# Small rotary attention with four heads at a time in quarters of the array, in place of two in halves

## What was changed

`rotary` and the packed form of `attention` are replaced for this stage by one block, `small_attention`. Its weights, tables and bias are loaded by the experts' block ahead of it, at the end of that block's own loads. Projections go to eight banks; keys, queries and their low and high parts are worked out in halves on VectorE and ScalarE; the values are the turned keys, transposed on TensorE, each head with a column of ones for the denominator. The parts are stacked by fp32r matmuls with a 0/1 matrix (`pick`), four heads in the four quarters of 32 rows: 24 rows of parts and a row for the shift, so the shift needs no matmul of its own. There are 8 periods (four heads, half the queries) of 8 groups (128 keys). In a group TensorE does four score matmuls in row quarters, four maxima units of the period after (one head, 128 queries, 512 keys each, in turn into two banks), one SIDE job at most, and four products with the values in column quarters. VectorE reduces each unit with one instruction of 128 x 512; in the first period, before the loop, it reduces two units with one of 128 x 1024. The output is turned (T), divided by the denominators, turned back (B) and projected (Y).

```diff
-def rotary(nc, held, name, XT, w_dram, tables, scratch, VR, scale):
+def small_attention(nc, held, name, ready, X, XT, ident, const, scale):
...
+    QUADS, HEADS, DH = 4, 4, 8
+    PERIODS, GROUPS = 2 * QUADS, NT
+    SHIFT_ROW, AHEAD = 3 * DH, 4
+    UNITS = 4 * HEADS * (N // CHUNK)
+    W, COS, SIN, PICK_IN, WO, BIAS = [const[n] for n in ("W", "cos", "sin", "pick", "wo", "bias")]
+    QH_PICK, QL_PICK, KH_PICK, KL_PICK = range(4)
...
+        A, B = sb("A", [P, N]), sb("B", [P, N])
+        PICK = sb("PICK", [P, 4 * P], F32R)
+        Q, K = sb("Q", [P, N]), sb("K", [P, N])
+        QH, QL, KH, KL = [sb(n, [P, N], F32R) for n in ("QH", "QL", "KH", "KL")]
+        QS = [sb(f"QS{i}", [P, N], F32R) for i in range(2)]
+        KS = [sb(f"KS{i}", [P, N], F32R) for i in range(2)]
+        V = sb("V", [P, NT, 16, 32])
+        PR = [sb(f"PR{i}", [P, HEADS, HALF]) for i in range(3)]
+        NM = sb("NM", [P, 4, HEADS, 32])
+        MX = [sb(f"MX{i}", [P, 4, HEADS, 2]) for i in range(2)]
+        OT, OQ = sb("OT", [P, HALF]), sb("OQ", [P, HALF])
+        RDEN = sb("RDEN", [P, 16])
+        S = [psum(f"S{i}", 2) for i in range(2)]
+        XB = psum("XB", 2)
+        O, SIDE = psum("O", 1), psum("SIDE", 1)
...
+        jobs = {(-1, GROUPS - 1): ("M", 0)}
+        for p in range(PERIODS):
+            if p:
+                jobs[p, 1], jobs[p, 3], jobs[p, 5] = ("T", p - 1), ("B", p - 1), ("Y", p - 1)
+            if p + 1 < PERIODS:
+                jobs[p, 7] = ("M", p + 1)
+            if p % 2 == 0 and p + 2 < PERIODS:
+                jobs[p, 2], jobs[p, 4], jobs[p, 6] = ("K0", p // 2 + 1), ("K1", p // 2 + 1), ("Q0", p // 2 + 1)
+            elif p % 2 and p + 1 < PERIODS:
+                jobs[p, 6] = ("Q1", p // 2 + 1)
+        jobs[PERIODS, 1], jobs[PERIODS, 3], jobs[PERIODS, 5] = [(kind, PERIODS - 1) for kind in "TBY"]
+        number = {job: n for n, (_, job) in enumerate(sorted(jobs.items()))}
...
+            @block.gpsimd
+            def _(pool):
+                pool.memset(V[:], 1.0).then_inc(filled, 1)
+                pool.memset(NM[:], 0.0).then_inc(filled, 1)
...
-                sp.wait_ge(step, 19)
-                for to, parts in (("q", ("qh", "qh", "ql")), ("k", ("kh", "kl", "kh"))):
-                    for i, n in enumerate(parts):
-                        sp.dma_start(scratch[to][:, i, :, :], PARTS[n][:].bitcast(F32)).then_inc(out, 16)
-                sp.wait_ge(out, 96)
...
+                def pick(terms, q, half, out):
+                    rows = QUARTER[q]
+                    for i, (which, parts) in enumerate(terms):
+                        last = pe.matmul(out, PICK[rows, which * P:(which + 1) * P], parts[rows, halves(half)],
+                                         start=i == 0, stop=i == len(terms) - 1)
+                    return last
+                KEYS, QUERIES = [(KH_PICK, KH), (KL_PICK, KL)], [(QH_PICK, QH), (QL_PICK, QL)]
+                def scores(out, p, t, c, j):
+                    q, half = divmod(p, 2)
+                    rows = QUARTER[j]
+                    at = half * HALF + t * P
+                    return pe.matmul(out, QS[q % 2][rows, at:at + P], KS[q % 2][rows, c * CHUNK:(c + 1) * CHUNK],
+                                     start=True, stop=True)
+                def maximum(k):
+                    if k >= 2:
+                        pe.wait_ge(x_free, k - 1)
...
+                    scores(XB[:, halves(k % 2)], p, t, c, j).then_inc(x_done, 1)
+                def side(job):
+                    kind, of = job
+                    n = number[job]
+                    last = None
+                    if n:
+                        pe.wait_ge(side_free, n)
+                    if kind == "M":
+                        pe.wait_ge(shift_ready, of + 1)
+                        for t in range(4):
+                            last = pe.transpose(SIDE[:, t * P:(t + 1) * P], NM[:, t, :, :].rearrange("p j e -> p (j e)"),
+                                                ident[:])
+                    elif kind[0] == "K":
+                        last = pick(KEYS, of, int(kind[1]), SIDE[:])
+                    elif kind[0] == "Q":
+                        last = pick(QUERIES, of, int(kind[1]), SIDE[:])
+                    elif kind == "T":
+                        pe.wait_ge(evac, of + 1)
+                        for t in range(4):
+                            last = pe.transpose(SIDE[:, t * P:(t + 1) * P], OT[:, t * P:(t + 1) * P], ident[:])
+                    elif kind == "B":
+                        for t in range(4):
+                            last = pe.transpose(SIDE[:, t * P:(t + 1) * P], OQ[:, t * P:(t + 1) * P], ident[:])
+                    else:
+                        for t in range(4):
+                            last = pe.matmul(SIDE[:, t * D:(t + 1) * D], OT[:, t * P:(t + 1) * P], WO[:, of // 2, :],
+                                             start=True, stop=True)
+                    last.then_inc(side_done, 1)
+                def tiles(p, t):
+                    g = p * GROUPS + t
+                    q, half = divmod(p, 2)
+                    if t == 0:
+                        pe.wait_ge(side_free, number["M", p] + 1)
+                    for pair in range(2):
+                        if g:
+                            pe.wait_ge(p_done, 2 * (g - 1) + pair + 1)
+                        for h in range(2):
+                            rows = QUARTER[2 * pair + h]
+                            last = pe.matmul(S[pair][:, halves(h)], KS[q % 2][rows, t * P:(t + 1) * P],
+                                             QS[q % 2][rows, halves(half)], start=True, stop=True)
+                        last.then_inc(s_done, 1)
+                def products(g):
+                    p, t = divmod(g, GROUPS)
+                    if t == 0 and p:
+                        pe.wait_ge(evac, p)
+                    pe.wait_ge(p_done, 2 * g + 2)
+                    for j in range(HEADS):
+                        last = pe.matmul(O[QUARTER[j], :], V[:, t, HEADS * (p // 2) + j, :], PR[g % 3][:, j, :],
+                                         start=t == 0, stop=t == NT - 1)
+                    last.then_inc(pv_done, 1)
+                pe.wait_ge(*ready)
+                for w, at in ((2, (XB, XB)), (3, (O, SIDE)), (0, (S[0], S[0])), (1, (S[1], S[1]))):
                     for half in range(2):
-                        pe.matmul(BANK[2 * i + half][:], W[i][:], XT[:, half * 512:(half + 1) * 512],
-                                  start=True, stop=True).then_inc(projected, 1)
-                pe.wait_ge(step, 4)
-                for t in range(NT):
-                    for i in range(2):
-                        pe.matmul(BANK[2 * i + t // 4][:, t % 4 * P:(t % 4 + 1) * P], XT[:, t * P:(t + 1) * P],
-                                  W[2 + i][:], start=True, stop=True).then_inc(projected, 1)
+                        out = at[half][:, halves(half)] if at[0] is at[1] else at[half][:]
+                        pe.matmul(out, W[:, w, :], XT[:, halves(half)], start=True, stop=True).then_inc(projected, 1)
+                for half in range(2):
+                    pe.wait_ge(turned, 3 * half + 3)
+                    for t in range(4):
+                        k = half * HALF + t * P
+                        last = pe.transpose(XB[:, k:k + P], K[:, k:k + P], ident[:])
+                    last.then_inc(v_turned, 1)
+                pe.wait_ge(pick_in, 1)
+                for half in range(2):
+                    pe.wait_ge(split, 1 + half)
+                    pe.wait_ge(turned, 7 if half == 0 else 11)
+                    pick(KEYS, 0, half, (O, SIDE)[half][:]).then_inc(picked, 1)
+                for half in range(2):
+                    pe.wait_ge(split, 3 + half)
+                    pe.wait_ge(turned, 15 + half)
+                    pick(QUERIES, 0, half, S[0][:, halves(half)]).then_inc(picked, 1)
+                pe.wait_ge(packed, 4)
+                for i in range(UNITS // 2):
+                    if i >= 3:
+                        pe.wait_ge(lead_free, i - 2)
+                    else:
+                        pe.wait_ge(v_copied, 2)
+                    for h in range(2):
+                        last = scores((S[1], XB, S[0])[i % 3][:, halves(h)], *unit(2 * i + h))
+                    last.then_inc(lead_done, 1)
+                pe.wait_ge(lead_free, UNITS // 2)
+                side(("M", 0))
+                for k in range(AHEAD):
+                    maximum(k)
+                for p in range(PERIODS):
+                    for t in range(GROUPS):
+                        g = p * GROUPS + t
+                        tiles(p, t)
+                        units = units_of(p, t)
+                        for k in units[:2]:
+                            maximum(k)
+                        if (p, t) in jobs:
+                            side(jobs[p, t])
+                        if g:
+                            products(g - 1)
```

(232 more changed lines are left out.)

34 lines of the change are left out of this document (20 added, 14 removed).

## The program it belongs to

```python
def _L1_attn_ref(x, Wq, Wkv, Wout, bout):
    H, DH = 16, 8
    q, kv = split(x @ Wq), split(x @ Wkv)      # (16, 1024, 8)
    q, kv = _apply_rotary(freqs, q), _apply_rotary(freqs, kv)
    q = q * DH ** -0.5
    attn = jax.nn.softmax(einsum('bmd,bnd->bmn', q, kv), axis=-1)
    out = einsum('bij,bjd->bid', attn, kv)
    return merge_heads(out) @ Wout + bout
x = x + _L1_attn_ref(_layernorm(x), L1_attn_Wq, L1_attn_Wkv, L1_attn_Wout, L1_attn_bout)
```

## Baseline

| | before |
|---|---|
| median of 3 runs | 4618.46 us |
| profiled execution, its own time | 4600.18 us |
| its span | 4598.4 us |
| TensorE, weight load, VectorE, ScalarE, GpSimd busy | 94%, 52%, 48%, 39%, 68% |
| stretch 2935 to 3235 us (self-attention of layer 2) of 300 us: TensorE, VectorE, ScalarE busy | 268.78, 178.02, 114.39 us |
| granted TensorE clock in that stretch, and in 2895 to 2935 us | 0.98, 0.50 |

### Profiler output for the unedited kernel

One profiled execution on the slowest core, in us unless ns is written; L12 is line 12 of the kernel. 1 busy time (PEld: TensorE's weight loads), 2 busy tenths in 40 slices (PEclk: granted clock), 3 DMA queues, 4 the chain that ended last, 5 costly groups with the idle time before them and its releaser, 6 DMA issues. The chain is left out here.

```text
span 4598.4 us, 69354 instructions
## 1 busy us (share of the span) xinstructions
PE 4301.6 (94%) x25904; PEld 2382.7 (52%) x25904; DVE 2227.8 (48%) x2764; ACT 1803.9 (39%) x2082; POOL 3141.8 (68%) x1379
## 2 busy tenths in 40 slices
PE   7999799999999999999999968599899999999968
PEld 3555455555555555555555446244455555555436
DVE  4555655555454555555455112456565545455212
ACT  2333244444444444444444422133234444444422
POOL 3556279989898988989899930000048989899950
PEclk9999899999999999999999979799779999999979
DMA  1000000000000000000000001100000000000001
GB/s 34 5 5 2 4 2 1 2 2 2 2 2 2 2 2 2 3 2 2 2 1 2 1 17 46 40 9 12 4 1 2 2 2 1 1 1 2 1 12 30
DMA packets 30387, 30.95 MB, mean 7 GB/s; under 512 B 6929, under 2 KB 22786, under 8 KB 30082
## 3 DMA queue, kind: packets, MB, share of 16 engines
q1 hardware_dynamic: 28626, 24.39, 1.8%
q10 hardware_dynamic: 1456, 2.46, 0.2%
HBM read 23.17 MB, written 3.67 MB: 6 GB/s over the span
## 5 line engine op out<-in xcount | busy, mean ns | idle before, releaser
L410 POOL TENSOR_TENSOR c_SUM<-c_SUM,c_PR 128x1024 f32<-128x1024 f32 (+1 forms) x1176 | 2792.9, 2375 | 263.9 <-ACT c_PR L490 158.7
L568 DVE TENSOR_REDUCE c_MX<-c_XB 128x2 f32<-128x1024 f32 (+2 forms) x1156 | 1394.3, 1206 | 1224.0 <-PE c_XB L690 1223.0
L490 ACT ACTIVATE c_PR<-c_S 128x1024 f32<-128x1024 f32 (+1 forms) x1224 | 1194.7, 1023 | 1694.9 <-PE c_S L735 1579.8
L753 PE MATMUL c_O<-c_PR,c_V 128*64 128x512 f32 (+1 forms) x4896 | 1197.0, 607 | 2.8 <-ACT c_PR L490 2.8
L753 PEld LDWEIGHTS c_O<-c_PR,c_V 128*64 128x64 f32 (+1 forms) x4896 | 294.0, 136 | 568.4 <-issue 394.1
L735 PE MATMUL c_S<-c_SH,c_ONE 64*128 64x512 f32 x2448 | 482.0, 389 | 0.0
L490 ACT ACTIVATE a_PR<-a_S 128x1024 f32<-128x1024 f32 x256 | 248.7, 1022 | 444.9 <-PE a_S L735 444.9
L568 DVE TENSOR_REDUCE a_MX<-a_XB 128x2 f32<-128x1024 f32 x246 | 301.2, 1224 | 188.0 <-PE a_XB L690 96.6
L690 PE MATMUL c_XB<-c_KHM,c_QH 64*128 64x512 f32 x1632 | 369.5, 448 | 11.7 <-DVE c_MX L568 7.7
L735 PE MATMUL c_S<-c_QH,c_KHM 64*128 64x512 f32 x1728 | 348.3, 399 | 8.5 <-ACT c_PR L490 8.4
L735 PE MATMUL c_S<-c_QH,c_KLM 64*128 64x512 f32 x1728 | 341.5, 391 | 0.0
(11 more groups left out here) (209 smaller groups left out, 4352.7 us busy)
## 6 DMA issues: line engine op xcount, KB each, us to landing
f_W<-in_L_w SPq DMA_DIRECT2D x34, 256.0 KB, 2.7
CTX<-in_ctx ACTq DMA_DIRECT2D x12, 192.0 KB, 4.4
a_KS<-scratch_k SPq DMA_DIRECT2D x16, 96.0 KB
a_QS<-scratch_q SPq DMA_DIRECT2D x16, 96.0 KB
scratch_q<-rot_qh SPq DMA_DIRECT2D x2, 512.0 KB, 4.6
scratch_k<-rot_kh SPq DMA_DIRECT2D x2, 512.0 KB, 6.2
c_WQ<-in_L_xattn_Wq SPq DMA_DIRECT2D x12, 64.0 KB, 1.8
c_WO<-in_L_xattn_Wo SPq DMA_DIRECT2D x12, 64.0 KB, 1.8
```

Source lines behind the costliest of these rows:

```text
L410: pool.tensor_tensor(out[0:kp], out[0:kp], tile[0:kp], ALU.add).then_inc(summed, 1)
L490: act.activation(PR[u % BUFS][0:kp, :, :].rearrange("p h q -> p (h q)"), S[u % 2][0:kp, :], ACT.Exp)\
L568: dve.tensor_reduce(MX[:, q:q + tiles, :, column], bank[:].rearrange("p (h k) -> p h k", h=2) [:, :, 0:tiles * m].rearrange("p h (q k) -> ...
L753: last = pe.matmul(O[ROWS[h], :], V[pair.par][0:kp, t, ROWS[h]], PR[u % BUFS][0:kp, h, :], start=t == 0, stop=t == TILES - 1)
```

## Forecast, written ahead of the run

The stage was taken as bound by the exchange of TensorE and VectorE. Loop start near 2908, 64 groups x 3.5 = 224 and tail 9 end near 3141 instead of 3287: 146 us saved, 4470 us, 8 in 10 between 4428 and 4545.

## Measured

The kernel now needs 2.7% less time.

The changed kernel takes 4492.16 us (median of 4 runs, 4482.98 to 4509.64) against 4617.07 us: ratio 0.9733, 95% interval 0.9697 to 0.9768, faster by 125 us. Timed again, against 4615.33 us, it took 4513.68 us, ratio 0.9773 (0.9748 to 0.9798), 102 us.

What follows compares the result with a forecast made beforehand.

Steps and rivals of the forecast that it cites:

- The stage's last addition to X: End of the stage: forecast near 3141 us instead of 3287, 146 us saved.
- The start: Before the loop: projections to packing 18 us, sixteen leading maxima 20, shifts and first units 5; loop starts near 2908.
- Four column quarters: Loop's products with the values: about 1.0 us with four column quarters at once, against 1.94 in column halves.
- The rival that the chip runs only two quarters at a time: Loop's products: each group would cost 0.9 us more, 4525 us in all; no chance of its own given.
- The group's length: One loop group: about 3.9 us with a transpose, 2.9 to 3.3 without, as VectorE runs dry between maxima.
- VectorE's four maxima: In each loop group: four half-width reductions, by halving about 2.6 us.
- the mean of 3.5 us for each group: Loop: mean over groups with and without a transpose; 64 x 3.5 = 224 us.
- a fall of the clock: Loop: TensorE drops from 2.4 to 1.2 GHz, group about 6.5 us, time about 4660 us; slower given 0.04.

## Afterwards

### Why the prediction was right, and what it priced wrongly

The forecast was a gain of 146 us, 4470 us in all; measured were 4492 us, and 4514 us when timed again, gains of 125 and 102 us. The main cause of the gain is the one forecast, in two parts: the stage no longer waits for tables and for a trip to memory before its loop, and the loop handles four heads where it handled two. In the traces the stage went from 430.4 to 339.9 us, 90.5 less, and the rest of the kernel took the same: 35.0 us up to the first exponential (83.2 to 48.2 us), 52.3 in the loop (335.2 to 282.9 us), 3.2 behind it.

That the medians' 125 us come nearer to the forecast is not its merit: the execution traced before was 16.9 us under its median and the one traced after 17.5 us over its own, and 90.5 and these make the 125. How those 34 us divide between the stage and the rest of the kernel is not known. The stage's last addition to X was forecast 146 us earlier and came 88 us earlier (3286.8 to 3198.6 us).

A group, below, is one step of the loop: four heads, 128 keys and 512 queries, with four maxima, four products with the values, and at most one side job (transposes, packing or the output projection). The stage has 64.

- **The start was priced right.** The loop was forecast to begin near 2908 us and did so at 2907.1. With the loads and the trip to memory put back, TensorE waited 9.39 us for the loads and 14.82 us for the trip, and the start took 70.5 in place of 48.2 us. The remaining 13 us are, by the traces, 22 less in the rebuilt projection, rotation and packing and 9 more for a lead of maxima twice as long; no run put these back by themselves.
- **Four column quarters work at once, as forecast.** The products of four heads took 1.07 us at the full clock, forecast about 1.0; put back into halves (a run that mixes the heads of a pair in the output) they took 1.94 us, and a group without a side job 4.16 in place of 3.29 us. The rival that the chip runs only two quarters at a time is out. The Trainium skill, TensorEngine Tiling (Array Packing), section Theoretical Speedup, gives up to two times for a dimension of at most 64 and up to four times for one of at most 32; for quarters against halves that is up to two times, an estimate from these figures. The trace shows 1.8 (1.94 over 1.07).
- **The quarters are not the whole of the loop's gain.** With the products alone in halves the loop took 292.4 us, still 42.8 less than before, at a lower clock (0.92 against 0.99). That part lies in what else the new loop does: scores of four heads at a time, maxima of half the width in turn into two banks, and no matmuls for the shift, which took 51.5 us of TensorE's records before. No run took these apart.
- **The group's length was priced right at the full clock.** Forecast were 2.9 to 3.3 us without a transpose and 3.9 with one; measured 3.3 to 3.5 and 3.9 to 4.4. (VectorE's four maxima, put at about 2.6 us "by halving", are 2.45 by halving and measured 2.74, 4 x 0.686.)
- **The step that failed is the mean of 3.5 us for each group, because it took the full clock for the whole loop.** The first to last exponential took 282.9 us, 4.5 us a group (over 63 intervals), against 224 forecast. The granted clock was 0.67 in the mean, and at 1.2 GHz most groups took 4.8 to 5.8 us. The forecast named a fall of the clock as the rival that would make the kernel slower, at 6.5 us a group and for the whole loop. It came true for about two thirds of the loop's time, and cost 1.5 to 1.9 us a group, not 3; the stated range was wide enough for that.
- **What brings the clock down: TensorE's two waits for VectorE in each group**, 0.54 us and less, with as little between them as the changed loop has. With the waits partly filled by matmuls that change nothing, of 32 rows each (0.31 us of a wait is left), the clock stayed at 1.00 once it was up, the stage took 291.3 in place of 333.5 to 339.9 us, and the kernel 4459.8 us, although TensorE had more to do. With VectorE's reductions cut to half the keys the waits ahead of a pair were 0.29 us, the clock stayed up too, and the kernel took 4431.3 us. The waits follow from the order in which each group has products and side work between its second and third maximum, so that VectorE runs dry and then is waited for. That unfilled waits matter, and that thin matmuls alone do not bring the clock down, is shown by both runs. But waits of the same length did little harm where the products between them were in halves: the clock was 0.92. Whether that is the products' length or the columns they fill is open, and so is why one trace has the clock up at one place and another elsewhere (in the first, four of the six rises in the loop came right behind the group with the output projection).
- **So column quarters gained less than they were worth.** Halves cost 0.87 us a group at the full clock, 56 us in 64 groups, but the loop with halves ran at a clock of 0.92 and its stage was only 10.7 to 17.1 us longer. Shorter work between waits was paid for with a slower clock: some 42 to 49 us of the stage, by the run with matmuls of 32 rows added.

### What to carry to other kernels

When a change leaves TensorE less to do between its waits, look at its granted clock before pricing the gain: here TensorE looked 93% busy at 1.2 GHz (27.86 of 30 us) and 80% busy at 2.4 GHz (8.04 of 10 us), and the second was the faster. This loop, in which TensorE exchanges small results with VectorE, became faster when TensorE had matmuls to do while it waits, as these delayed nothing: 32 us by the medians, against the better of the two times of the changed kernel. Additions that made each group longer gained nothing in the median (4491.7 us). Price each part of such a change at both clocks, and take a spread of the times as a possible sign that the clock moves.

### What was not expected of the hardware

Work added to TensorE made the kernel faster: four matmuls more in most groups, 4459.8 against 4492.2 us. The same code, the leading maxima of the first cross-attention, ran at 2.4 GHz in one execution and at 1.2 GHz in another, between 540 and 560 us, and the layer norm ahead of the stage then began at 2859.7 and 2875.3 us. Of the two kinds of added matmuls it was the smaller one, 32 rows, that gained: with 128 rows the kernel took 4491.7 us, at a mean clock of 0.96 in the loop.
